# One part for tokens, attention and weight quantisation in a language-model block, with turns taken batch by batch

## The chip, the core and the metric

The kernel runs on one core of a Trainium2 chip. The metric is the device time of one execution in microseconds (us); the time that stands for a kernel is the median of its runs.

## What is computed

Two sequences of 1024 token ids go through one transformer block of width 512. Cut to what matters:

```
h = weight[x] + 2.0 * einsum('bsr,rd->bsd', lora_A[x], lora_B)
# attention: 16 heads of 32, causal, on the normalised h
q, k, v = split(einsum('btc,fc->btf', layernorm(h), W_qkv))
h = h + softmax(causal(q @ k.T / sqrt(32))) @ v @ W_out.T
# feed-forward of 1408, both operands of each product rounded to 8-bit floats by row
g, u = qlinear(layernorm(h), w_gate), qlinear(layernorm(h), w_up)   # out rows in down_reorder order
h = h + qlinear(silu(g) * u, w_down)
# qlinear: w_scale = max|row| / 448;  qw = fp8(W / w_scale);  y = qx * sx @ (qw * w_scale).T
```

## The kernel before

The program has three parts, one after the other, with a barrier between two of them.

**prepare** quantises the feed-forward weights and makes the tokens' inputs. `steps` (L211) runs over 26 weight tiles: 4 tiles of `w_down` (128 x 1408) and 11 each of `w_gate` and `w_up` (128 x 512). With every second weight tile (every one at the start and the end) goes one of the 16 token tiles of 128 tokens. A token tile needs two gathers by GpSimd (POOL): the embedding rows and the low-rank rows (L322). TensorE (PE) turns the low-rank rows (L527) and multiplies them by `lora_B` (L531), VectorE (DVE) adds and takes the statistics (L411 to L419), POOL makes the reciprocal root (L329, L332), DVE normalises (L425), PE turns the result (L538), and ScalarE (ACT) and DVE write its high and low part into `xT` (L490, L430), which holds both batches. A weight tile needs a row maximum, a scaling on ACT (L469), three rounding steps on DVE, a fourth on POOL (L341), PE transposes and a copy.

**attend** makes 8 turns: turn i is group i // 2 (four heads) of batch i % 2. In a turn the engines run 48 slots (12 steps of 4). The attention of turn i and the pieces of turn i + 1 are interleaved by a table of slots: pieces "k" before slot 0, "q" at slots 0 and 1, "v" and its transposes "vt" at slots 6, 9, 12, 14, for the first batch's turns also the next group's weights ("w", four pieces, slots 15 to 18), and from slot 19 the 48 score pieces "s" that find the row maxima. All pieces take their PSUM banks from one ring of three (`work`), in order: a piece waits until the piece three before it has been read out. `k` and `q` are copied by DMA into stacks that the scores read (L772). POOL adds up the probabilities (L687), one add per step; exponentials are on ACT (L1021). Before turn 0 the pieces of turn 0 run with nothing beside them. Every engine keeps its own order, written out by `turns` (L737). A PE instruction for slot n therefore also waits for all that stands ahead of it.

```
            for slot in range(NS * SLOTS):
                if before is not None and slot == finish_slot:
                    finish(*before)
                if now is not None:
                    attend_slot(*now, slot // SLOTS, slot % SLOTS)
                if ahead is not None:
                    for piece in AT[weights][slot]:
                        prepare(*ahead, piece, NUMBER[ahead[0], piece])
```

**feed** turns `W_out` (L1459), projects the attention output for each of 16 token tiles (L1442) and runs the feed-forward in a pipeline.

Of the kernel before, what the change touches and what calls it, by code (L numbers as in the profile page):

```python
# [22 lines left out]

# [38 lines left out]
SHIFT = 2.0 ** 20  # L62


def build(nc, x, tok_w, lora_a, lora_b, w_qkv, w_out, w_gate, w_up, w_down, up_idx, down_idx, out):

    h_dram = nc.dram_tensor("h_scratch", (NT, P, D), F32, kind="Internal").ap()
    attnT_dram = nc.dram_tensor("attnT_scratch", (G, P, B * S), F32, kind="Internal").ap()
    wguT_dram = nc.dram_tensor("wguT_scratch", (P, KC, 2 * I_FF), BF16, kind="Internal").ap()
# [3 lines left out]
    with ExitStack() as top:  # L73
        identf = top.enter_context(nc.sbuf_tensor("identf", [P, P], F32))
        identb = top.enter_context(nc.sbuf_tensor("identb", [P, P], BF16))
        onesf = top.enter_context(nc.sbuf_tensor("onesf", [P, HD], F32))
        xT = top.enter_context(nc.sbuf_tensor("xT", [P, 2, KC, B * S], F32R))

        w_rows = top.enter_context(nc.sbuf_tensor("w_rows", [P, KC, D], F32))

        flat = xT[:, :, :, :].rearrange("p a k n -> p (a k n)").bitcast(F32)
        ends = [0]
        for words in (KC * I_FF, NI * D // 2, NF * P):
            ends.append(ends[-1] + words)
        wguT, wdT, srow = (flat[:, i:j] for i, j in zip(ends, ends[1:]))
        feed_weights = (wguT.bitcast(BF16).rearrange("p (k n) -> p k n", k=KC),
                        wdT.bitcast(BF16).rearrange("p (k n) -> p k n", k=NI),
                        srow, w_rows[:, :, :])
        half = I_FF // 2
        scales = wscale_dram.to_broadcast([P, NF * P])  # L90
        feed_loads = [(feed_weights[0], wguT_dram),
                      (feed_weights[1], wdT_dram.rearrange("(k p) n -> p k n", p=P)),
                      (srow[:, 0:D], scales[:, 0:D])]
        for k in range(2):
            for y in range(2):
                to, begin = D + (2 * k + y) * half, D + y * I_FF + k * half
                feed_loads.append((srow[:, to:to + half], scales[:, begin:begin + half]))
        feed_loads.append((feed_weights[3], w_out.rearrange("(t p) n -> p t n", p=P)))
        w_qkv_groups = w_qkv.rearrange("(y g p) n -> y g p n", y=3, p=P)
# [23 lines left out]
def later(n, k):  # L123

    return not isinstance(n, int) or n >= k


def prepare(nc, ctx, identf, identb, onesf, xT, w_rows, w_qkv, x, tok_w, lora_a, lora_b, w_gate,
            w_up, w_down, down_idx, h_dram, wguT_dram, wdT_dram, wscale_dram):

    sb, ps, sem = allocators(nc, ctx, "prep")
    SLOTS = 4
    AHEAD = 2
    EARLY = 8
    didx = sb("didx", [P, NI], I32)  # L140
    gu_rows = sb("gu_rows", [P, SLOTS, D])
    down_rows = sb("down_rows", [P, KC, I_FF])
    scaled = sb("scaled", [P, 2, I_FF])
    magic = sb("magic", [P, 2, I_FF], U32)
    rounded = sb("rounded", [P, 2, I_FF], BF16)
    row_max = sb("row_max", [P, 2])
    row_scale = sb("row_scale", [P, 2])
    all_scales = sb("all_scales", [P, NF])
    row_rscale = sb("row_rscale", [P, 2])
    scale_rows = sb("scale_rows", [NF, P])  # L150
    wguT = sb("wguT", [P, KC, 2 * I_FF], BF16)
    wdT = sb("wdT", [P, NI, D], BF16)
    tok_ids = sb("tok_ids", [P, NT], I32)
    emb = sb("emb", [P, 2, D])
    lrow = sb("lrow", [P, 2, RANK])
    lrowT = sb("lrowT", [RANK, 2, P])
    lb = sb("lb", [RANK, D])
    hid = sb("hid", [P, 2, D])
    stats = sb("stats", [P, 2, 6])
    mean_var = sb("mean_var", [P, 2, 2])  # L160
    var_eps = sb("var_eps", [P, 2])
    rstd = sb("rstd", [P, 2])
    minus_half = sb("minus_half", [P, 1])
    eps = sb("eps", [P, 1])
    xn = sb("xn", [P, 2, D])
    wturned = [ps(f"wturned{u}", [P, 2048], BF16) for u in range(2)]
    turned = [ps(f"turned{u}", [P, D]) for u in range(2)]
    lora = ps("lora", [P, D])
    lturned = ps("lturned", [P, D])

    idx_in = sem("idx_in")
    gu_in = [sem(f"gu_in{k}") for k in range(SLOTS)]
    down_in = [sem(f"down_in{n}") for n in range(KC)]
    ident_made = sem("ident_made")
    row_max_made = sem("row_max_made")
    row_scale_made = sem("row_scale_made")
# [1347 lines left out]
```

## Time and profile before

| | |
|---|---|
| median of the runs | 969.47 us (968.24 to 970.54) |
| the profiled execution | 967.15 us; its span 965.4 us |
| PE, DVE, POOL, ACT busy | 80%, 67%, 53%, 43% of the span |
| prepare, first to last instruction | 0 to 157 us |
| attend before its first turn | 161 to 221 us |
| eight turns | 221 to 710 us |
| feed | 715 to 965 us |

A busy share says how long an engine worked, averaged over parts with different limits. Which engine sets the time of a part has to be read from the waits inside it.

### The profile page before, as it was taken

Reading aid. Unit: us, or ns where it says so; the run is one execution under the profiler, and the core shown is the slowest. Engines: PE = TensorE matmul, PEld = TensorE weight load, DVE = VectorE, ACT = ScalarE, POOL = GpSimd, SP = SyncE. Lnnn points to the kernel's source line nnn. Section 1 sums busy time; section 2 is a strip of 40 time slices with the busy share of each in tenths; the row PEclk is TensorE's granted clock in tenths of the full one; section 3 lists DMA queues with packets and bytes.
Section 4 is the critical chain, followed back from the end, with each engine's and each line's share of the span. In section 5 each row is a group of like instructions: output and inputs, shape, how many; then the busy total and the mean of one; then the engine's idle time right before and its main releaser. Section 6 shows DMA issues by size and latency. Waiting matters only on the chain. (4 is left out here: it accounts for less than half of the span.)

```text
span 965.4 us, 12118 instructions
## 1 busy us (share of the span) xinstructions
PE 774.3 (80%) x4197; PEld 449.8 (47%) x4197; DVE 645.7 (67%) x1038; ACT 418.4 (43%) x613; POOL 511.2 (53%) x373
## 2 busy tenths in 40 slices
PE   2545545799989999999999998997948888998864
PEld 0222223566556466565564664654323444454431
DVE  3999995192572852845638538276625999999993
ACT  2333332102524524335354253453615677667753
POOL 3968865103575743947557468474101365565542
PEclk9999996858999999999999999998959899999996
DMA  6324552504205015032070230580032112110000
GB/s 199 87 89 138 158 181 77 131 1 112 54 13 142 1 46 142 12 93 51 14 175 1 64 93 12 142 296 24 7 102 77 34 66 66 55 44 23 22 22 34
DMA packets 43823, 74.74 MB, mean 77 GB/s; under 512 B 9453, under 2 KB 20871, under 8 KB 43639
## 3 DMA queue, kind: packets, MB, share of 16 engines
q1 hardware_dynamic: 38375, 59.85, 20.9%
q0 software_dynamic: 5392, 14.16, 5.8%
q8 instruction: 33, 0.54, 0.3%
q14 instruction: 23, 0.19, 0.1%
HBM read 31.63 MB, written 16.92 MB: 50 GB/s over the span
## 5 line engine op out<-in xcount | busy, mean ns | idle before, releaser
L687 POOL TENSOR_TENSOR attn_probs<-attn_probs 128x2048 f32<-128x2048 f32 (+3 forms) x70 | 227.4, 3248 | 104.2 <-PE attn_outT L931 70.5
L1070 DVE TENSOR_REDUCE attn_part_max<-attn_work 128x1 f32<-128x512 f32 (+3 forms) x384 | 191.9, 547 | 98.8 <-PE attn_work L914 76.3
L1021 ACT ACTIVATE attn_probs<-attn_scoresT 128x1024 f32<-128x1024 f32 (+1 forms) x192 | 151.2, 811 | 132.3 <-PE attn_scoresT L973 103.7
L911 PE MATMUL attn_work<-attn_k_stack,attn_q_stack 96*128 96x512 f32 (+3 forms) x384 | 145.4, 440 | 17.1 <-DVE attn_part_max L1070 8.3
L888 PE MATMUL attn_work<-xT,attn_w 128*128 128x512 f32 x576 | 148.2, 412 | 1.3 <-DVE attn_w L1061 1.3
L970 PE MATMUL attn_scoresT<-attn_q_stack,attn_k_stack 98*128 98x512 f32 (+3 forms) x384 | 125.1, 401 | 4.8 <-DMA attn_q_stack<-attn_max_rows 3.1
L888 PEld LDWEIGHTS attn_work<-xT,attn_w 128*128 128x128 f32 x576 | 111.1, 198 | 31.6 <-issue 8.9
L911 PEld LDWEIGHTS attn_work<-attn_k_stack,attn_q_stack 96*128 96x128 f32 x384 | 77.5, 210 | 78.5 <-issue 41.0
L1453 PE MATMUL feed_gu<-xT,feed_xT 128*128 128x352 bf16 x512 | 84.1, 319 | 25.2 <-DVE feed_gu_sb L1357 25.2
L931 PE MATMUL attn_outT<-attn_probs,attn_v 128*32 128x512 f32 (+3 forms) x768 | 85.5, 518 | 2.4 <-ACT attn_probs L1021 1.1
L970 PEld LDWEIGHTS attn_scoresT<-attn_q_stack,attn_k_stack 98*128 98x128 f32 x384 | 72.8, 200 | 27.1 <-ACT attn_probs L1021 11.1
L1453 PEld LDWEIGHTS feed_gu<-xT,feed_xT 128*128 128x128 bf16 x512 | 48.8, 99 | 58.6 <-DVE feed_gu_sb L1357 33.1
L1056 DVE TENSOR_TENSOR attn_qk<-attn_work,attn_qk 128x512 fp32r<-128x512 f32 x32 | 22.1, 692 | 79.0 <-ACT attn_qk L991 79.0
L531 PE MATMUL prep_lora<-prep_lb,prep_lrowT 16*128 16x512 f32 x32 | 33.1, 1135 | 46.4 <-ACT prep_lrowT L486 46.4
L991 ACT ACTIVATE attn_qk<-attn_work 128x512 fp32r<-128x512 f32 x32 | 19.1, 597 | 106.1 <-PE attn_work L888 106.1
L914 PE MATMUL attn_work<-attn_mask_keys,identb 128*128 128x128 bf16 x256 | 62.1, 245 | 0.0
L1442 PE MATMUL feed_proj<-feed_woT,feed_attn_in 128*128 128x512 f32 x128 | 60.4, 616 | 1.6 <-DVE feed_h L1372 0.9
L1098 DVE RECIPROCAL attn_rdenom<-attn_rdenom 128x128 f32<-128x128 f32 x64 | 57.1, 925 | 6.0 <-ACT attn_rdenom L1041 5.9
L849 POOL TENSOR_TENSOR attn_go<-onesf 128x1 f32<-128x1 f32 x8 | 1.5, 192 | 109.9 <-DVE attn_qk L1056 109.9
L973 PE MATMUL attn_scoresT<-attn_mask_queries,identb 128*128 128x128 bf16 x256 | 58.7, 235 | 0.0
L1357 DVE SCALAR_TENSOR_TENSOR feed_gu_sb<-feed_gu,feed_x_scale,xT 128x1408 f32<-128x1408 f32 x32 | 53.7, 1678 | 4.8 <-PE feed_gu L1453 4.8
L1482 PE MATMUL feed_down<-xT,feed_tT 128*128 128x512 bf16 x176 | 44.6, 406 | 5.4 <-ACT feed_tT L1299 5.4
(117 smaller groups left out, 1183.1 us busy)
## 6 DMA issues: line engine op xcount, KB each, us to landing
attn_q_stack<-attn_qk SPq DMA_DIRECT2D x96, 128.0 KB, 3.2
attn_k_stack<-attn_qk POOLq DMA_DIRECT2D x64, 128.0 KB, 4.7
h_scratch<-prep_hid SPq DMA_DIRECT2D x16, 256.0 KB, 2.0
attn_k_stack<-attn_qk SPq DMA_DIRECT2D x32, 128.0 KB, 3.9
attnT_scratch<-attn_attnT SPq DMA_DIRECT2D x16, 256.0 KB, 2.4
feed_attn_in<-attnT_scratch SPq DMA_DIRECT2D x16, 256.0 KB, 2.8
feed_h_in<-h_scratch SPq DMA_DIRECT2D x16, 256.0 KB, 3.1
out_dram<-feed_y SPq DMA_DIRECT2D x16, 256.0 KB, 2.0
```

The lines of the kernel that those rows point to most:

```text
L687: eng.tensor_tensor(sums_at(s), sums_at(s), probs[:, PROBS_SLOT[s], :, 0:nq], ALU.add).then_inc(probs_added, 1)
L888: mm = pe.matmul(bank[:, :], w[:, y, wp, kc, :], xT[:, xp, kc, b * S + c * C:b * S + (c + 1) * C], start=(m == 0 and kc == 0), stop=(m == ...
L911: mm = pe.matmul(bank[:, 0:nk], q_stack[b][0:3 * HD, h, t * P:(t + 1) * P], k_stack[b][0:3 * HD, h, k0:k0 + nk], start=True, stop=not diag ...
L914: mm = pe.matmul(bank[:, nk - P:nk], identb[:, :], mask_keys[:, :], start=False, stop=True)
L931: mm = pe.matmul(outT[h * HD:(h + 1) * HD, q0 - c * C:q0 - c * C + nq], v[b][:, j, h * HD:(h + 1) * HD], probs[:, PROBS_SLOT[s], h, 0:nq], ...
L970: mm = pe.matmul(scoresT[hp][:, h2, 0:nq], k_stack[b][0:3 * HD + 2, h, j * P:(j + 1) * P], q_stack[b][0:3 * HD + 2, h, q0:q0 + nq], start= ...
L973: mm = pe.matmul(scoresT[hp][:, h2, 0:P], identb[:, :], mask_queries[:, :], start=False, stop=True)
L1021: act.activation(probs[:, PROBS_SLOT[s], hp * 2:hp * 2 + 2, 0:nq], scoresT[hp][:, :, 0:nq], ACT.Exp, scale=SM_SCALE).then_inc(probs_made, 1)
L1070: dve.tensor_reduce(part_max[:, k0 // C, h, t:t + 1], work[u][:, 0:nk], AX_X, ALU.max, negate=True).then_inc(work_free[u], 1)
L1098: dve.reciprocal(rdenom[:, cols], rdenom[:, cols]).then_inc(rdenom_made, 1)
L1442: mm = pe.matmul(proj[:, :], attn_in[:, u, k, :], woT[:, k, :], start=(k == 0), stop=(k == KC - 1))
L1453: mm = pe.matmul(gu[:, k, 0:GC], xT[:, m % 2, kc, :], wguT[:, kc, begin:begin + GC], start=(kc == 0), stop=(kc == KC - 1))
```

## The change

The first two parts become one. What it does:

- Turns go batch by batch: turn i is group i % 4 of batch i // 4. The split weights of a group (`w`, 1.5 MB) are made once, saved to memory (`save_w`) and read back for the second batch (`reload_w`). Group 0's weights are made first, group 1's before turn 0, groups 2 and 3's in turns 0 and 1.
- `xT` holds one batch. The first batch's eight token tiles come first, then the k and q pieces of turn 0, then the second batch's eight token tiles, whose turned values wait in `late` and are split into `xT` in turn 2 (pieces "xh", slots 15 to 18).
- The feed-forward weights are no longer quantised at the start. 19 units do it in turns 0 to 6: 11 units of 128 gate and 128 up rows (1024 wide, gathered by `down_reorder` order on POOL), and 8 half tiles of `w_down` (768 or 640 wide, loaded by SP). A unit has five stages at fixed slots (`UNIT_AT`). The four rounding steps of DVE and POOL become two DVE steps and one ACT step (`Abs`). The result of one unit goes through one staging buffer (`unit_stage`) to memory, in runs of 256 bytes.
- `W_out` is turned in the last turn, and the first four tiles of attention output and of `h` are loaded there; feed begins with its first projection.

```
...
+    for plan in ("ggg", "ggg", "ggg", "dg", "dg", "d", "d"):
...
+    UNIT_AT = [{"load": -18, "max": 2, "bar": 4, "round": 7, "turn": 10},
+               {"load": -16, "max": 3, "bar": 9, "round": 12, "turn": 15},
+               {"load": 9, "max": 11, "bar": 14, "round": 16, "turn": 18}]
...
+    front += [(0, "w", c) for c in range(KC)]
+    front += list(token_steps(0, QT))
+    front += [(0, kind, c) for kind in "kq" for c in range(NC)]
+    front += list(token_steps(QT, NT))
...
+            kind, at, part = UNITS[k]
+            if kind == "gu":
+                to = wguT_dram.rearrange("p k (y n) -> p (k y) n", y=2)[:, :, at * P:(at + 1) * P]
...
+            sp.dma_start(to, unit_stage[:, 0:unit_width(k)].rearrange("p (k c) -> p k c", c=P)
+                         ).then_inc(unit_stored, 16)
...
+        def gather_unit(k):
+            _, n, _ = UNITS[k]
+            if k == 0:
+                pool.wait_ge(didx_in, 16)
+            if k >= 2:
+                pool.wait_ge(unit_rounded_made, k - 1)
...
+                if c >= 1:
+                    act.wait_ge(unit_stored, 16 * c)
+                act.activation(unit_stage[:, 0:unit_width(c)], work[u][:, :].bitcast(BF16)[:, 0:unit_width(c)],
+                               ACT.Copy).then_inc(work_free[u], 1)
...
```

The places of the order that matter follow. ACT, from the exponentials of slots 4 and 5 to slot 16, in a turn without weight pieces, before: L1021 is an exponential, L1001 and L1005 copy v and vt.

```order
L1021 ACTIVATE attn_probs<-attn_scoresT 128x2x384 x2
L1001 ACTIVATE attn_qk<-attn_work 128x512
L1021 ACTIVATE attn_probs<-attn_scoresT 128x2x256 x2
L1001 ACTIVATE attn_qk<-attn_work 128x512
L1021 ACTIVATE attn_probs<-attn_scoresT 128x2x128
L1005 ACTIVATE attn_v<-attn_work 128x512
L1021 ACTIVATE attn_probs<-attn_scoresT 128x2x128
L1005 ACTIVATE attn_v<-attn_work 128x512
L1021 ACTIVATE attn_probs<-attn_scoresT 128x1024 x3
```

The end of the same stretch on ACT in turn 2 of the change: L952 is the exponential, L905 and L913 are a unit's "bar" stage (two copies and an `Abs`), L919 copies the turned unit out, L898 is "xh".

```order
L952 ACTIVATE attn_probs<-attn_scoresT 128x2x128
L884 ACTIVATE attn_v<-attn_work 128x512
L905 ACTIVATE late<-late,attn_row_rscale 128x512 x2
L913 ACTIVATE late<-late 128x1024
L898 ACTIVATE xT<-late 128x1024
L919 ACTIVATE w_rows<-attn_work 128x1024
L952 ACTIVATE attn_probs<-attn_scoresT 128x1024
L898 ACTIVATE xT<-late 128x1024
```

Unit stages now stand between exponentials that used to be neighbours, and before the copies that free the ring's banks.

DVE in turn 2 of the change, between the last "q" piece and the score pieces: L1015 to L1031 are the "max" stage, L1038 and L1044 the "round" stage. Before, no row stood there.

```order
L1015 TENSOR_REDUCE attn_row_max<-late 128x2
L1029 TENSOR_SCALAR attn_all_scales<-attn_row_max 128x2
L1031 RECIPROCAL attn_row_rscale<-attn_all_scales 128x2
L1038 SCALAR_TENSOR_TENSOR late<-late 128x1024
L1044 SCALAR_TENSOR_TENSOR late<-late 128x1024
L1015 TENSOR_REDUCE attn_row_max<-late 128x2
L1029 TENSOR_SCALAR attn_all_scales<-attn_row_max 128x2
L1031 RECIPROCAL attn_row_rscale<-attn_all_scales 128x2
L1038 SCALAR_TENSOR_TENSOR late<-late 128x1024
L1044 SCALAR_TENSOR_TENSOR late<-late 128x1024
```

The maximum of the turn's third unit stands ahead of the rounding of its second.

POOL in a turn of the change, from the end of the last turn's output (L650) on: L624 is a unit's gather, L396 an add of probabilities.

```order
L650 TENSOR_TENSOR attn_attnT<-attn_out_copy,attn_rdenom 128x512
L624 DMA late<-in_L_ffn_w_gate_dram,attn_didx 128x512
L624 DMA late<-in_L_ffn_w_up_dram,attn_didx 128x512
L396 TENSOR_TENSOR attn_probs<-attn_probs 128x4x256
L396 TENSOR_TENSOR attn_probs<-attn_probs 128x4x128
L396 TENSOR_TENSOR attn_probs<-attn_probs 128x2048 x3
L624 DMA late<-in_L_ffn_w_gate_dram,attn_didx 128x512
L624 DMA late<-in_L_ffn_w_up_dram,attn_didx 128x512
L624 DMA late<-in_L_ffn_w_gate_dram,attn_didx 128x512
L624 DMA late<-in_L_ffn_w_up_dram,attn_didx 128x512
L396 TENSOR_TENSOR attn_probs<-attn_probs 128x2048
```

Six gathers have come in among the adds, the first pair behind a wait for a unit's rounding.

## Rows read from the trace of the kernel before

**Rows 1.** Busy time by engine in turn 3; the first two columns are the stretch and its length.

```profile
418.00:479.00 61.00, 58.04 (x356) 35.41 (x355) 34.56 (x65) 25.43 (x36) 39.03 (x21) 1.00 0.25 62
```

**Rows 2.** Timeline of SP: start, length; L801, which stands once at each turn's end.

```profile
220.70 1.15 SPq L801 DMA_DIRECT2D attn_q_stack<-attn_max_rows  x2
...
285.99 2.08 SPq L801 DMA_DIRECT2D attn_q_stack<-attn_max_rows  x2
...
415.39 1.16 SPq L801 DMA_DIRECT2D attn_q_stack<-attn_max_rows  x2
...
476.40 1.16 SPq L801 DMA_DIRECT2D attn_q_stack<-attn_max_rows  x2
...
663.70 2.17 SPq L801 DMA_DIRECT2D attn_q_stack<-attn_max_rows  x2
```

**Rows 3.** Timeline of POOL: its first gather, then first and last of a tile's four.

```profile
4.46 1.23 POOL L322 DMA_INDIRECT prep_emb<-in_L_tok_weight_dram,prep_tok_ids  x1 [2.57 <-DMA prep_tok_ids<-in_x_dram]
...
107.04 0.33 POOL L329 TENSOR_TENSOR prep_var_eps<-prep_mean_var,prep_eps 128x1 f32<-128x1 f32 x1 [0.30 <-DVE prep_mean_var L419]
...
109.75 0.96 POOL L322 DMA_INDIRECT prep_lrow<-in_L_tok_lora_A_dram,prep_tok_ids  x1 [0.30 <-issue]
```

**Rows 4.** Groups of prepare by form: busy time, mean ns, idle time before them.

```profile
L531 PE MATMUL prep_lora<-prep_lb,prep_lrowT 16*128 16x512 f32 x32 | 33.1, 1135 | 46.4 <-ACT prep_lrowT L486 46.4
```

**Rows 5.** Timeline of PE before turn 0.

```profile
161.04 2.95 PE L895 MATMUL attn_work<-identf,w_rows 128*128 128x128 f32 x12 [5.27 <-PEq L100]
...
165.25 18.91 PE L888 MATMUL attn_work<-xT,attn_w 128*128 128x512 f32 x72 [1.26 <-DVE attn_w L1061]
...
191.60 0.45 PE L911 MATMUL attn_work<-attn_k_stack,attn_q_stack 96*128 96x128 f32 x1 [4.61 <-issue]
```

**Rows 6.** Timeline of turn 3, engine by engine.

```profile
429.51 1.51 ACT L1021 ACTIVATE attn_probs<-attn_scoresT 128x768 f32<-128x768 f32 x2
...
429.60 0.69 DVE L1056 TENSOR_TENSOR attn_qk<-attn_work,attn_qk 128x512 fp32r<-128x512 f32 x1 [2.76 <-ACT attn_qk L991]
...
434.66 1.28 POOL L858 TENSOR_TENSOR attn_attnT<-attn_out_copy,attn_rdenom 128x512 f32<-128x512 f32 x1
...
434.80 3.00 PE L888 MATMUL attn_work<-xT,attn_w 128*128 128x512 f32 x12
...
440.38 0.66 PE L901 MATMUL attn_work<-identf,attn_qk 128*128 128x128 f32 x4
...
442.25 0.33 PE L911 MATMUL attn_work<-attn_k_stack,attn_q_stack 96*128 96x128 f32 x1
```

**Rows 7.** Groups of feed by form: operations nearest to a unit's stages.

```profile
L1343 ACT ACTIVATE feed_x_bar<-feed_centred,feed_x_rstep 128x512 f32<-128x512 f32 x16 | 11.6, 723 | 3.0 <-DVE feed_x_rstep L1413 3.0
...
L1308 ACT ACTIVATE feed_t_grid<-feed_t_bar 128x1408 f32<-128x1408 f32 x16 | 22.0, 1377 | 0.5
...
L1299 ACT ACTIVATE feed_tT<-feed_turned 128x1408 bf16<-128x1408 bf16 x16 | 21.2, 1327 | 5.1 <-PE feed_turned L1470 5.1
...
L1390 DVE SCALAR_TENSOR_TENSOR feed_t_bar<-feed_t_grid,feed_t_bar 128x1408 f32<-128x1408 f32 x16 | 25.9, 1616 | 4.2 <-ACT feed_t_grid L1308 4.2
...
L1422 DVE TENSOR_REDUCE feed_t_max<-feed_t 128x1 f32<-128x1408 f32 x16 | 25.9, 1620 | 0.6
...
L1470 PE MATMUL feed_turned<-identb,feed_t_rounded 128*128 128x128 bf16 x176 | 13.0, 225 | 9.2 <-DVE feed_t_rounded L1396 8.4 <-ACT feed_xT L1335 0.8
```

**Rows 8.** DMA issues, with us to landing, and the hardware queue.

```profile
prep_emb<-in_L_tok_weight_dram,prep_tok_ids POOLq DMA_INDIRECT x16, 3.6
...
q1 hardware_dynamic: 38375, 59.85, 20.9%
```

**Rows 9.** Timeline of ACT in turn 4, which has weight pieces.

```profile
497.60 0.60 ACT L1001 ACTIVATE attn_qk<-attn_work 128x512 f32<-128x512 f32 x1 [5.54 <-DMA attn_k_stack<-attn_qk]
```

**Rows 10.** Timeline of PE at the start of feed: first two projections.

```profile
719.39 5.56 PE L1442 MATMUL feed_proj<-feed_woT,feed_attn_in 128*128 128x512 f32 x8 [0.69 <-ACT feed_woT L1292]
...
725.83 3.67 PE L1442 MATMUL feed_proj<-feed_woT,feed_attn_in 128*128 128x512 f32 x8 [0.88 <-DVE feed_h L1372]
```

More of the change, by code:

```diff
@@ L94, in build, with parts @@
[L94 to L99, printed above, removed]
+        def parts(words, *sizes):
+            ends = list(itertools.accumulate(sizes, initial=0))
+            assert ends[-1] <= 2 * KC * S
+            return [words[:, i:j] for i, j in zip(ends, ends[1:])]
@@ L656, in attend @@
-    AT = {weights: slots(weights) for weights in (False, True)}
+    LAST_SLOT = NS * SLOTS - 1
+    UNITS, UNITS_OF, UNIT_COLS = [], [], 0
+    CUT = 6 * P
+    PARTS = [(0, CUT), (CUT, I_FF)]
+    pairs, downs = iter(range(NI)), iter(range(KC))
+    for plan in ("ggg", "ggg", "ggg", "dg", "dg", "d", "d"):
+        first = len(UNITS)
+        for kind in plan:
+            if kind == "g":
+                UNITS.append(("gu", next(pairs), 0))
+            else:
+                n = next(downs)
+                UNITS += [("down", n, 0), ("down", n, 1)]
+        UNITS_OF.append(range(first, len(UNITS)))
@@ new lines, in scale_tiles, with token_steps @@
+    def scale_tiles(k):
+        return sum(1 for j in range(k + 1) if UNITS[j][0] == "gu" or UNITS[j][2] == 1)
+    ORDER = [[[] for _ in range(NS * SLOTS + 1)] for _ in range(TURNS + 1)]
+    def token_steps(begin, end):
+        for m in range(begin, end + 3):
+            if m == begin:
+                yield from ((None, "la", m), (None, "la", m + 1), (None, "lm", m))
+            if m + 2 < end:
+                yield None, "la", m + 2
+            if m + 1 < end:
+                yield None, "lm", m + 1
+            if begin <= m - 2 < end:
+                yield None, "tt", m - 2
+            if m < end:
+                yield None, "th", m
+                if m + EMBS < NT:
+                    yield None, "tg", m + EMBS
+            if begin <= m - 1 < end:
+                yield None, "tn", m - 1
+            if begin <= m - 3 < end and m - 3 < QT:
+                yield None, "tl", m - 3
@@ L861, in attend_slot, with token @@
[L861 to L870 removed]
+        pool.wait_ge(half_made, 2)
+        turns(prepare, attend_slot, finish, 8)
     @block.tensor
     def _(pe):
[L874 to L877 removed]
+        def token(kind, m):
+            u = m % 2
+            if kind == "la":
+                pe.wait_ge(emb_in[m % EMBS], m // EMBS * 32 + 32)
+                if m >= 1:
+                    pe.wait_ge(l_copied, m)
+                pe.transpose(lturned, lrow[:, m % LROWS, :], identf[:, :]).then_inc(l_turned, 1)
+            elif kind == "lm":
+                pe.wait_ge(l_copied, m + 1)
+                if m >= 2:
+                    pe.wait_ge(h_made, m - 1)
+                pe.matmul(lora[u], lrowT[:, u, :], lb, start=True, stop=True).then_inc(l_mm, 1)
+            else:
+                pe.wait_ge(xn_made, m + 1)
+                if m >= 2:
+                    pe.wait_ge(x_hi, m - 1)
+                if 2 <= m < QT + 2:
+                    pe.wait_ge(x_lo, m - 1)
+                for c in range(KC):
+                    mm = pe.transpose(turned[u][:, c * P:(c + 1) * P], xn[:, u, c * P:(c + 1) * P], identf[:, :])
+                mm.then_inc(x_turned, 1)
```

1182 lines of the change are left out of this document (568 added, 614 removed).

## The prediction

> **What bounds the kernel now.** I read the profile in this order: the timeline of SP for the marks that stand once per turn, the busy time by engine inside one turn, the timelines of the three engines around that turn's middle, and the groups and DMA issues for prices. The marks [rows 2] say that a turn without weight pieces lasts 61.0 us (415.39 to 476.40), one with them 65.3 (220.70 to 285.99), and the seven intervals together 663.70 - 220.70 = 443.0. Inside such a turn PE works 58.04 of 61.00 us at full clock, while DVE has 34.56, ACT 25.43 and POOL 39.03 [rows 1]. So the turns are PE's, with only 3 us of gaps; whatever is added on PE, or holds up what PE waits for, lengthens them. Before 220.70 it is different: quantising 26 weight tiles and making 16 token tiles lasts until 157 us with PE mostly waiting. There the bound is the chain over DVE, ACT and POOL, and nothing of attention lies beside it. The change takes weight work out of the place where PE waits and puts it where PE is full.
>
> The sum is made against the profiled execution, 967.15 us. The median of the runs shown, 969.47, is 2.3 above it, and I add that at the end.
>
> **A. Before the first turn.** The mark is 220.70 now [rows 2]. Afterwards:
> - POOL issues eight gathers first, from 4.46 at 1.23 each [rows 3], so until about 14.5. PE needs an identity that POOL casts behind them; it starts at about 15. Group 0's weight split costs 4.2 (161.04 to 165.25 [rows 5]): 19.2.
> - Eight token steps. What paces one without weight work is POOL: two gathers, two small operations and waits from 107.04 to 109.75 + 0.96 = 110.71, that is 3.67 [rows 3]. PE's share is less: 33.1 / 16 = 2.07 for the low-rank product [rows 4] and near 0.9 of transposes. I take 3.9 with handover, so 19.2 + 31.2 = 50.4, and 3.6 for the last tile's normalising, turning and splitting: 54.0.
> - k and q of turn 0 are four of the six pieces that last 18.91 together [rows 5]: 12.6, so 66.6.
> - Second batch: 4.7 to the first tile's end, four tiles with gathers at 3.9, four without at 3.0 (PE's share), so 99.0. The DMAs that write the q and k stacks lie beneath this; now PE waits for them ahead of its first score piece, the 4.61 at 191.60 [rows 5].
> - v is the other third of 18.91 with its transposes, and group 1's weights are split: 11.5 together, so 110.5.
> - Score pieces and maxima: 220.70 - 191.60 = 29.1 [rows 2, 5], so 139.6.
>
> This term is 139.6 - 220.7 = **-81**. Bounds: a step cannot be quicker than PE's 3.0 (12 steps x 0.9, -11); it may be 5.4 if gathers and DVE hold each other up (+20).
>
> **B. Turns 0 to 6.** A unit's stages occur nowhere in the trace before, so I price them by the feed's nearest operations, scaled from 1408 to 1024 columns [rows 7]: "max" 1620 ns x 0.727 = 1.2 plus two small ones, 1.65; "bar" two copies of 723 ns and an Abs of 1.0 us, 2.5; "round" two of 1.18, 2.4; copy out 0.97; a transpose 74 ns (13.0 us over 176). On PE alone, 11 units of 8 and 8 half tiles of 6 or 5 are 132 transposes, 9.8 us in all. If the other engines' stages hid entirely, that would be the cost. They do not, because they stand in order ahead of operations that PE waits for. I laid them into turn 3's timeline [rows 6]:
> - The exponentials of slots 4 and 5 run from 429.51 to 431.0. The two "max" stages stand on DVE behind the q piece of 429.60 and end at 431.95 and 433.6. ACT's first "bar" waits for the first of them and stands ahead of exponential 5, which moves from 431.0 to 435.3. PE needs it four slots later and stalls 1.0; the v piece of 434.80 ends at 438.8.
> - ACT then has v's copy, the second "bar" (to 441.9) and unit 1's copy out (to 442.95). POOL's gather for the third unit waits for the first rounding (437.0), lands near 441.9 by the 3.6 of an issue [rows 8], and its "max" stands on DVE ahead of the second rounding, which so ends at 446.0. PE has come to that unit's transposes (slot 15) at 442.4: a stall of 3.6.
> - Third "bar" 447.5, third rounding 450.0; PE is at slot 18 from 448.2 and stalls about 2. The first score piece, at 442.25 now, starts at 450.6, and the third waits for the third unit's copy, which waits until the second unit's store has landed: 8.6 to 11.5 late.
>
> The ring of three banks passes each such wait on to the piece behind; score pieces cannot make it up, since PE had 3 us of gaps in the turn. Price by turn over a bare 61.0: turns 0 and 1, three units +8.0 and the weight pieces +4.3 (65.3 - 61.0): +12.3 each. Turn 2, three units and "xh" (four copies on ACT, four subtractions on DVE, about 1.1 each, in the same slots): +14.5. Turns 3 and 4, two units: +8 each. Turns 5 and 6, one: +2.5 each. That is 427.0 + 60.1 = 487.1, against 443.0: **+44**. The weight pieces fall from three turns to two, and the wait of 5.54 for the k stack beside the weights' load [rows 9] goes; the bare 61.0 counts both. The four late gathers of the third slot pair hold POOL 5 us and delay an add of probabilities by about 4; it is covered by the exponentials' lead of some slots, so I cost it at nothing; without that cover it is 4 us in each of five turns, 20. Bounds of the term: +2.4 (only PE's own 9.8 and 2 x 4.3 over 427.0) and +64 (the late add uncovered).
>
> The store of a unit goes out in runs of 256 bytes, 1024 packets. The hardware queue's mean packet took 0.209 x 16 x 965.4 / 38375 = 0.084 us [rows 8], so 1024 over 16 engines take 5.4, with 2 around it 7.4 at most by that row; the low end is 2.4. I take 5, nearer to the middle since many present packets are short too. The Trainium skill, "DMA: Bandwidth & Descriptors", Specifications, says that line rate needs transfers of 512 B and that smaller ones cost a read-modify-write; if that doubled a packet's 0.084, the store would land after 12.8 us, and rival 4 gives the sum by it. No row of before shows such a store apart.
>
> **C. Last turn.** W_out's transposes enter it: as much work as the 4.2 of the weight split [rows 5], in a turn of 46 us where pieces no longer fill PE. **+1.5** (0 to 4.2).
>
> **D. Feed.** Its transposes (4.2) are gone from the start. But the first projection costs 5.56 against 3.67 for the second [rows 10], and that slow start stays: 4.2 - 1.9, **-2.5** with the DMA wait.
>
> Sum: -81 + 44 + 1.5 - 2.5 = -38; 967.15 - 38 = 929, and with 2.3: **931 us**.
>
> **The rivals.**
> 1. The forecast, 905 to 955 for itself: 0.60.
> 2. The stages hide. Exponentials run ahead by enough slots and DVE has 26 us free per turn [rows 1]. Then B is +2.4, and the sum -80: **890 us**. For it, three engines have room on average; against it, the order on ACT and DVE, which is fixed, and the wait for rscale inside it. 0.20.
> 3. Faster, but less: token steps at 5.4, or POOL's late add uncovered, 20 us either way: **951 us** or somewhat above. For it, DVE and POOL work on the same tiles closely together. 0.16. The Trainium skill, "GPSIMD Engine Reference", Specifications, says that GpSimd shares its SBUF interfaces with VectorE; that would work in this direction.
> 4. Slower than before. One staging buffer serves all units, so ACT's copy of unit n waits, with the exponentials behind it, for unit n - 1 to land. In five turns the second copy has about 3 us for that and the third (or the next) about 5.5. At landing time L the cost is 5 x (L - 3) + 5 x (L - 5.5): 31 us at the 7.4 of the row's bound (962 us), and the gain of 38 is gone at L = 8.1. At 12.8 it is 85 us, **1016 us**. Against it: these waits overlap stalls I have counted, and L must be near the upper end of its bounds or beyond. 0.04.
>
> **How the numbers follow.** The likeliest is the first, 931. Below 900 lies 0.13 of rival 2's 0.20 (890, with some stalls left it reaches 900 and more); above 955 lie 0.05 of rival 3 and rival 4. So 900 to 955 holds nearly 8 in 10. About 0.2% (2 us) is what a measurement of this kernel can tell from no change. Slower by more: 0.03, from rival 4 beyond L = 8.1; within 0.2%: 0.01; faster: 0.96, all the rest.
>
> **What would show it.** A: the first mark of the new maxima DMA near 139.6, with token tiles 3.9 apart on POOL; far off with steps over 5. B: marks 73, 73, 75, 69, 69, 63.5 and 63.5 us apart; PE waiting for DVE's rounding at a unit's transposes, ACT idle before exponential 5 for rscale. If turns 0 and 1 come in at 65 to 67, rival 2 holds. If ACT's copies out show waits of 5 us and more for DMA, rival 4 holds. D: the first projection still near 5.6. The prediction is wrong above all if the stalls at slots 9, 15 and 18 do not add up, since later slots may have slack that I took as used.

## The result: slower, 994.05 us against 968.86

The changed kernel took 994.05 us (992.13 to 995.91, 4 runs), the kernel before 968.86 in the same runs: a ratio of 1.026 (95% interval 1.023 to 1.029). The forecast was 931, the range 900 to 955. The loss is 25 us and the profiled span says the same, 990.3 against 965.4.

The timeline of SP, with the line that stands once at each turn's end (L564, which was L801 in [rows 2]):

```profile
132.56 1.16 SPq L564 DMA_DIRECT2D attn_q_stack<-attn_max_rows  x2
214.86 1.85 SPq L564 DMA_DIRECT2D attn_q_stack<-attn_max_rows  x2
300.21 2.01 SPq L564 DMA_DIRECT2D attn_q_stack<-attn_max_rows  x2
388.54 1.75 SPq L564 DMA_DIRECT2D attn_q_stack<-attn_max_rows  x2
468.37 1.94 SPq L564 DMA_DIRECT2D attn_q_stack<-attn_max_rows  x2
549.74 1.90 SPq L564 DMA_DIRECT2D attn_q_stack<-attn_max_rows  x2
620.57 1.16 SPq L564 DMA_DIRECT2D attn_q_stack<-attn_max_rows  x2
689.94 1.16 SPq L564 DMA_DIRECT2D attn_q_stack<-attn_max_rows  x2
```

The first mark came at 132.6 instead of 220.7, 88 us gained (81 forecast). From the last mark to the end it was 300.4 instead of 301.7 (1.0 less forecast). Between them lie 557.4 us where there were 443.0: 114 us lost, with 44 forecast. The turns take 82.3, 85.4, 88.3, 79.8, 81.4, 70.8 and 69.4 us.

Busy time by engine in two of these turns: stretch and length, then PE, weight loads, DVE, ACT and POOL, the granted clock, DMA share and GB/s:

```profile
388.50:468.40 79.90, 64.37 (x374) 39.13 (x374) 47.49 (x79) 33.35 (x47) 41.77 (x23) 0.89 0.33 90
...
620.60:689.90 69.30, 62.43 (x370) 37.65 (x372) 46.56 (x74) 29.93 (x44) 40.13 (x21) 0.95 0.24 60
```

[rows 1] had 58.04 of 61.00 for PE at a granted clock of 1.00. Now PE is idle for 15.5 of 79.9 us, and its busy time has grown by 6.3 although the unit transposes in it are 2.2. The rest is the granted clock, 0.89 on average here: 1.00 from 404 to 416 us and 0.50 from 427 to 433, behind the wait that is shown next. Full speed is the level of 2.4 GHz, half that of 1.2. What PE waited for, from the first mark to the last:

```profile
PE attn_work L778 <- DVE late L1044: 66.4, 19, 11.2
PE attn_work L790 <- DVE attn_neg_max_parts L1095: 16.1, 7, 4.2
```

L778 is a unit's transposes, L1044 the second operation of its rounding. The middle of turn 3 shows how such a wait of 11.2 comes about. First DVE:

```profile
407.82 0.96 DVE L1038 SCALAR_TENSOR_TENSOR late<-late 128x768 f32<-128x768 f32 x1 [1.94 <-ACT late L913]
408.82 4.14 DVE L1044 SCALAR_TENSOR_TENSOR late<-late 128x768 bf16<-128x768 f32 x1
423.79 1.22 DVE L1015 TENSOR_REDUCE attn_row_max<-late 128x2 f32<-128x1024 f32 x1 [10.83 <-DMA late<-in_L_ffn_w_up_dram,attn_didx]
...
425.33 0.81 DVE L1038 SCALAR_TENSOR_TENSOR late<-late 128x640 f32<-128x640 f32 x1
426.17 0.82 DVE L1044 SCALAR_TENSOR_TENSOR late<-late 128x640 bf16<-128x640 f32 x1
```

POOL in the same stretch:

```profile
408.64 3.51 POOL L396 TENSOR_TENSOR attn_probs<-attn_probs 128x1536 f32<-128x1536 f32 x1 [8.58 <-ACT attn_probs L952]
412.11 1.99 POOL L650 TENSOR_TENSOR attn_attnT<-attn_out_copy,attn_rdenom 128x512 f32<-128x512 f32 x1
414.25 1.06 POOL L624 DMA_INDIRECT late<-in_L_ffn_w_gate_dram,attn_didx  x1 [0.15 <-issue]
415.62 0.97 POOL L624 DMA_INDIRECT late<-in_L_ffn_w_up_dram,attn_didx  x1 [0.31 <-issue]
```

SP and PE:

```profile
415.77 0.49 SPq L488 DMA_DIRECT2D attn_w<-w_scratch  x1
```

```profile
427.14 0.69 PE L778 MATMUL attn_work<-identb,late 128*128 128x128 bf16 x5 [11.23 <-DVE late L1044]
...
430.81 1.01 PE L778 MATMUL attn_work<-identb,late 128*128 128x128 bf16 x8 [0.58 <-DVE late L1044]
```

Three things are to be seen. The rounding of 768 columns took 0.96 us for its first operation and 4.14 for its second: it began 0.18 us after an add on POOL and ended 0.8 us behind it. POOL's gathers for the third unit left behind that add and the normalising, at 414.25 to 416.59. And they landed only by 423.79, 7.2 us after they were issued, where [rows 8] had 3.6; at 415.77 the 1.5 MB read-back of the split weights was issued. The third unit's maximum waits for that landing on DVE, the second unit's rounding stands behind it, and PE, in order, waits for that. Then 8 transposes last 1.01 where a group of 8 in turn 0 took 0.61: they stand in the stretch with a granted clock of 0.50.

Turns 0 and 1 have no read-back, and their third gather did not meet it. There the wait at the second unit's transposes was 6.2 and 7.6 us; in turns 2, 3 and 4 it was 11.0, 11.2 and 10.7.

### The profile page after: what moved, and what is told of

The parts are those of the page before. It is cut to its first block and busy times, and to the rows that moved or that the text cites. A ratio compares the mean times of both kernels' runs of the same rounds, so it can differ in the third digit from the quotient of the medians.

```text
span 990.3 us, 11746 instructions
## 1 busy us (share of the span) xinstructions
PE 792.3 (80%) x4197; PEld 459.0 (46%) x4197; DVE 660.5 (67%) x971; ACT 435.8 (44%) x607; POOL 469.8 (47%) x356
## 5 line engine op out<-in xcount | busy, mean ns | idle before, releaser
L396 POOL TENSOR_TENSOR attn_probs<-attn_probs 128x2048 f32<-128x2048 f32 (+3 forms) x70 | 228.8, 3269 | 185.0 <-PE attn_outT L803 112.5
L952 ACT ACTIVATE attn_probs<-attn_scoresT 128x1024 f32<-128x1024 f32 (+1 forms) x192 | 151.4, 810 | 136.8 <-PE attn_scoresT L849 86.5
L765 PE MATMUL attn_work<-attn_k_stack,attn_q_stack 96*128 96x512 f32 (+3 forms) x384 | 152.2, 458 | 9.8 <-DVE attn_part_max L1082 8.6
L741 PE MATMUL attn_work<-xT,attn_w 128*128 128x512 f32 x576 | 152.5, 419 | 0.0
L846 PE MATMUL attn_scoresT<-attn_q_stack,attn_k_stack 98*128 98x512 f32 (+3 forms) x384 | 137.4, 434 | 7.7 <-ACT attn_probs L952 5.6
L765 PEld LDWEIGHTS attn_work<-attn_k_stack,attn_q_stack 96*128 96x128 f32 x384 | 82.4, 223 | 76.4 <-issue 41.2
L1452 PE MATMUL feed_gu<-late,feed_xT 128*128 128x352 bf16 x512 | 85.5, 322 | 24.3 <-DVE feed_gu_sb L1354 24.3
L803 PE MATMUL attn_outT<-attn_probs,attn_v 128*32 128x512 f32 (+3 forms) x768 | 90.1, 544 | 1.4 <-ACT attn_probs L952 1.1
L846 PEld LDWEIGHTS attn_scoresT<-attn_q_stack,attn_k_stack 98*128 98x128 f32 x384 | 79.0, 218 | 25.0 <-ACT attn_probs L952 14.2
L1452 PEld LDWEIGHTS feed_gu<-late,feed_xT 128*128 128x128 bf16 x512 | 49.4, 100 | 58.4 <-DVE feed_gu_sb L1354 31.8
L1441 PE MATMUL feed_proj<-late,xT 128*128 128x512 f32 x128 | 61.2, 622 | 16.2 <-PEq L96 15.4
L778 PE MATMUL attn_work<-identb,late 128*128 128x128 bf16 x132 | 13.6, 259 | 66.4 <-DVE late L1044 66.4
L868 ACT ACTIVATE attn_qk<-attn_work 128x512 fp32r<-128x512 f32 x32 | 19.1, 597 | 103.5 <-PE attn_work L741 103.5
```

The lines of the kernel that those rows point to most:

```text
L396: eng.tensor_tensor(sums_at(s), sums_at(s), probs[:, PROBS_SLOT[s], :, 0:nq], ALU.add).then_inc(probs_added, 1)
L741: mm = pe.matmul(bank[:, :], w[:, y, wp, kc, :], xT[:, xp, kc, c * C:(c + 1) * C], start=(m == 0 and kc == 0), stop=(m == 2 and kc == KC - 1))
L765: mm = pe.matmul(bank[:, 0:nk], q_stack[u][0:3 * HD, h, t * P:(t + 1) * P], k_stack[u][0:3 * HD, h, k0:k0 + nk], start=True, stop=not diag ...
L803: mm = pe.matmul(outT[h * HD:(h + 1) * HD, q0 - c * C:q0 - c * C + nq], v[i % 2][:, j, h * HD:(h + 1) * HD], probs[:, PROBS_SLOT[s], h, 0: ...
L846: mm = pe.matmul(scoresT[hp][:, h2, 0:nq], k_stack[u][0:3 * HD + 2, h, j * P:(j + 1) * P], q_stack[u][0:3 * HD + 2, h, q0:q0 + nq], start= ...
L952: act.activation(probs[:, PROBS_SLOT[s], hp * 2:hp * 2 + 2, 0:nq], scoresT[hp][:, :, 0:nq], ACT.Exp, scale=SM_SCALE).then_inc(probs_made, 1)
```

## The experiments

Theory: the turns lost what they lost to one chain, the third unit's gather (issued late, landing late) and VectorE's order behind it, made worse by VectorE and POOL excluding each other, and by the lower clock behind each stall. Rivals: the order of two stages alone; batch-by-batch turns as such; stages too many wherever they stand.

**Third unit's maximum behind the second unit's rounding.**

```
-               {"load": 9, "max": 11, "bar": 14, "round": 16, "turn": 18}]
+               {"load": 9, "max": 13, "bar": 14, "round": 16, "turn": 18}]
```

> Only the third unit's "max" stage moves, from slot 11 to slot 13, so that it stands behind the second unit's rounding on VectorE. Theory (what binds is the landing of the third unit's gather, 423.79 in turn 3, and the chain max, bar, round of 5 to 7 us behind it): the wait at the second unit's transposes falls from 6.2 to 11.2 us to under 2, but reappears at the third unit's; 985 to 992 us against 994. Rival (the order of the two stages on VectorE is the cause): the waits go altogether, 50 us less, about 945.

Measured: 994.43 us, 1.029 (1.025 to 1.033) of the kernel before. The time did not move. PE's waits of this kernel in turns 2 and 3:

```profile
348.15 1.01 PE L778 MATMUL attn_work<-identb,late 128*128 128x128 bf16 x8 [14.31 <-DVE late L1044]
...
429.14 1.01 PE L778 MATMUL attn_work<-identb,late 128*128 128x128 bf16 x8 [13.42 <-DVE late L1044]
```

The wait left the second unit and stood, whole, at the third. So the order of the two stages is not the cause. What fits is the theory: the third unit's data land late, and its maximum, scaling and rounding still follow. Even the 2 to 9 us that the theory gave it did not show.

**The third unit late in the turn.**

```
-               {"load": 9, "max": 11, "bar": 14, "round": 16, "turn": 18}]
+               {"load": 9, "max": 20, "bar": 23, "round": 26, "turn": 29}]
```

> The third unit's stages move from slots 11, 14, 16, 18 to 20, 23, 26, 29; its gather stays at slot 9. Theory (the third unit's chain has no time between landing and slot 18): in five turns the waits of 6 to 11 and 0.6 to 5 us at the transposes go, and with them the stretch at the lower clock behind them, about 4 us a turn; turns of 70 instead of 80 to 88, 930 to 945 us. Rival (rings, ScalarE and VectorE are as tight among the score pieces): the waits move to slot 29 and the maxima's end, over 975 us.

Measured: 996.65 us, 1.030 (1.022 to 1.038). The theory missed by over 50 us; the rival was right that the wait would move. Where it went, on DVE, POOL and PE in turn 0:

```profile
183.71 1.21 DVE L1038 SCALAR_TENSOR_TENSOR late<-late 128x1024 f32<-128x1024 f32 x1
184.96 5.40 DVE L1044 SCALAR_TENSOR_TENSOR late<-late 128x1024 bf16<-128x1024 f32 x1
```

```profile
183.82 10.91 POOL L396 TENSOR_TENSOR attn_probs<-attn_probs 128x2048 f32<-128x2048 f32 x2 [2.77 <-ACT attn_probs L952]
```

```profile
191.82 1.17 PE L765 MATMUL attn_work<-attn_k_stack,attn_q_stack 96*128 96x512 f32 x2 [6.87 <-DVE attn_part_max L1082]
```

L1044 fell beside an add again, took 5.40 us, and held up the score maxima behind it, which free PE's banks. That wait of 6.87 came in each of the five turns with three units. The waits at the unit's transposes fell from 66.4 to 14.8 us in all, those at score pieces rose from 8.4 to 45.1. Room on average was no room here: in each of the five turns the rounding met an add of POOL.

**The read-back later.**

```
-                half[W_SLOT].append((ahead + 1, "wl", 0))
+                half[24].append((ahead + 1, "wl", 0))
```

> The read-back of the 1.5 MB of split weights moves from slot 15 to slot 24. Theory (it stands in the DMA queues ahead of the third unit's gather): the gather lands 3 us after its issue instead of 6.3 to 7.2 in turns 2, 3 and 4, so 3.5 us less in each, 983 us against 994; turns 0, 1, 5 and 6 as they are. Rival (the gather is late because POOL issues it late, and the transfer only seems slow): 992 to 996.

Measured: 982.25 us, 1.017 (1.012 to 1.021), 12 us less, as expected. Turns 2, 3 and 4 went from 88.3, 79.8, 81.4 to 84.8, 76.0 and 78.0. The maximum of the third unit in turn 3 shows the landing:

```profile
417.44 1.22 DVE L1015 TENSOR_REDUCE attn_row_max<-late 128x2 f32<-128x1024 f32 x1 [6.86 <-DMA late<-in_L_ffn_w_up_dram,attn_didx]
```

POOL had issued its second gather by 414.21, so it landed 3.2 us later, not 7.2. About a tenth of the turns' loss was a transfer placed beside a gather.

**No units at all.** Two of the places of the edit are shown:

```
                 for stage, slot in at.items():
+                    if stage != "turn":
+                        continue
...
         def store_unit(k, n):
-            freed(sp, n)
+            sp.wait_ge(stage_set, 9)
```

> The 19 units do no work: no loads, maxima, scaling, rounding, transposes and copies; only their stores remain, of a constant tile, and the scales are constant, so the feed-forward result is not that of the reference. Theory (all that the turns lost is the units' and what follows from their waits): turns of 61 to 66 us as before, 557 us for seven becomes 442, total about 880. Rival (turns taken batch by batch, with the save and read-back of weights and the second batch's inputs, cost part of it themselves): 900 or more.

Measured: 890.52 us, 0.920 (0.915 to 0.924), between the theory's 880 and the rival's 900. Its turns are 67.6, 65.5, 68.6, 63.0, 62.6, 61.3 and 61.6 us, 450.2 together against 442 expected. Turns taken batch by batch, with their save and read-back, the second batch's inputs and the 19 stores that stayed, therefore cost 7 us over the 443.0 of before; the units cost 107 of the 114. Its turn 3:

```profile
337.11:400.10 62.99, 60.02 (x354) 36.34 (x353) 34.57 (x65) 25.29 (x36) 39.06 (x21) 0.96 0.37 95
```

The sums over the seven turns split that 107: PE was busy 461.5 us with units and 422.5 without, idle 95.9 and 27.7. Of the 39.0 us more busy time 9.8 are the transposes at full clock, as forecast; the other 29, by difference, are matmuls that ran at the lower clock. 68 are idle time.

**The first add on VectorE**, on top of the later read-back:

```
-    def added_by_vector(i):
-        return i == TURNS - 1
+    def added_by_vector(i, s):
+        return i == TURNS - 1 or s == 1
```

> On top of the later read-back (982 us): the first add of probabilities of each turn (128 x 1536), which ran on POOL while VectorE's first rounding went from 1.22 to 4.4 us, is done by VectorE. Theory (VectorE's operation with two SBUF inputs stands still while POOL works): that rounding ends 3 us earlier less the 1.6 us of the add itself, POOL's gather for the third unit leaves 3 to 4 us earlier, and the waits at the second and third units' transposes shrink by about 3 us in five turns; 965 to 970 us. Rival (the long rounding has another cause, or the add on VectorE takes as much as it frees): 978 to 986.

Measured: 968.50 us, 0.999 (0.997 to 1.001), 14 us less than with the later read-back alone, in the interval expected, and level with the kernel before. It was reached by another way than the one expected. In the five turns with three units the waits at the second unit's transposes shrank by 0.6 to 1.8 us, not by 3, and these turns became shorter by 0.6, 0.7, 4.2, 0.9 and 2.8. The last two turns, of which the theory had said nothing, gave 8.0 of the 17 us: 70.8 and 69.4 became 66.7 and 65.6. They have no third unit and no gather in the middle, so that only the exclusion can act there. The last of them:

```profile
598.54:664.15 65.61, 59.80 (x370) 36.27 (x373) 43.94 (x75) 29.93 (x44) 36.27 (x20) 1.00 0.26 63
```

DVE took on an add and its busy time still fell from 46.56 to 43.94. In the changed kernel the roundings of both units in this turn met adds of POOL. The second unit's:

```profile
646.29 2.85 DVE L1038 SCALAR_TENSOR_TENSOR late<-late 128x640 f32<-128x640 f32 x1 [1.29 <-ACT late L913]
649.17 1.77 DVE L1044 SCALAR_TENSOR_TENSOR late<-late 128x640 bf16<-128x640 f32 x1
```

```profile
646.09 4.17 POOL L396 TENSOR_TENSOR attn_probs<-attn_probs 128x1024 f32<-128x1024 f32 x2
```

With the first add on DVE the same two operations stand clear of POOL, though the first unit's still take 0.95 and 3.02 beside an add of 128x1024:

```profile
625.18 0.82 DVE L1038 SCALAR_TENSOR_TENSOR late<-late 128x640 f32<-128x640 f32 x1 [0.86 <-ACT late L913]
626.04 0.82 DVE L1044 SCALAR_TENSOR_TENSOR late<-late 128x640 bf16<-128x640 f32 x1
```

PE's longest wait for a rounding in this turn went from 3.14 to 1.54, and the granted clock from 0.95 to 1.00. Of the 3.8 us that the turn became shorter, 2.8 are busy time of PE, with as many matmuls (370), and 1.0 is idle time. In the turns with three units the first rounding no longer met an add, and its second operation took 1.22 instead of 4.41 (0.96 instead of 4.14 for a half tile).

**Filling PE's stall**, in the changed kernel as it was:

```
             elif kind == "uturn":
+                turn = [c in r for r in UNITS_OF].index(True)
+                if c == UNITS_OF[turn][1] and len(UNITS_OF[turn]) == 3:
+                    for _ in range(20):
+                        pe.matmul(bank[:, 0:C], q_stack[turn % 2][0:3 * HD, 0, 0:P],
+                                  k_stack[turn % 2][0:3 * HD, 0, 0:C], start=True, stop=True)
```

> In the changed kernel TensorE does 20 products of 512 columns, whose results are overwritten, ahead of the wait for the second unit's rounding in the five turns with three units; they fit in waits of 6 to 11 us. Theory (the idle stretch lowers the granted clock, and the matmuls after it at the lower clock cost 4 to 5 us a turn): the granted clock of these turns rises from 0.84 to 0.89 to over 0.93 and the total falls by 12 to 20, to 975 to 982. Rival (the excess of TensorE's busy time has nothing to do with the idle stretch): 994 or more, the clock as it was.

Measured: 996.22 us, 1.027 (1.023 to 1.032): no gain. The fill covered only part of the stall; in turn 3 this stayed:

```profile
427.45 0.71 PE L783 MATMUL attn_work<-identb,late 128*128 128x128 bf16 x5 [6.78 <-DVE late L1049]
```

The transposes behind it are as slow as before (0.71 for five, 0.69 without the fill). The granted clock of the five turns was 0.91, 0.88, 0.87, 0.91 and 0.90, above the 0.84 to 0.89 without the fill but short of the 0.93 expected, and the added products are part of that mean. The run does not tell what a fill of the whole stall would do. It shows that PE may carry 20 products more per turn (4.3 us in turn 3) without a longer turn: the five turns took 416.3 us together, 417.2 without the fill. The stall is the chain's.

**Five units before the first turn**, beside the second batch's token tiles, two per turn after that:

```
-    for plan in ("ggg", "ggg", "ggg", "dg", "dg", "d", "d"):
+    for plan in ("ggggg", "gg", "gg", "gg", "d", "d", "d", "d"):
```

> Five of the 19 units are done before the first turn, beside the second batch's token tiles; every turn then has two units at the slots of the first two. Theory (the third unit's late gather makes most of the stall): turns of 69 to 71 us as turns 5 and 6 were, with 4 more for weight pieces in turns 0 and 1, some 500 for seven instead of 557; the part before the first turn grows by 10 (132.6 to 143); 945 to 955 us. Rival (the units cost as much in front as in the turns): over 975.

Measured: 972.00 us, 1.004 (1.001 to 1.006), a gain of 22 over the changed kernel but 17 to 27 short of what was expected. Its turns sum to 510.3 (500 expected). The first mark is at 158.97, 26 us later instead of 10: that is 5.3 us a unit, no bargain against the 107 / 19 = 5.6 in the turns, except that it is the third unit that leaves.

Two turns of this run show what the lower clock costs by itself:

```profile
383.03:452.31 69.28, 62.42 (x366) 37.63 (x366) 46.57 (x74) 29.89 (x43) 40.12 (x21) 0.95 0.34 92
452.31:524.11 71.80, 64.92 (x366) 39.49 (x366) 46.57 (x74) 29.99 (x43) 40.16 (x21) 0.90 0.33 89
```

Both have 366 matmuls and the same waits of PE, the longest of 3.14 us at the second unit's transposes. Behind that wait the granted clock was 0.61 in the first (413.5 to 420.0 us) and 0.50 in the second (484.4 to 491.0). PE was busy 2.50 us longer, and the turn lasted 2.52 longer.

**The second unit's transposes at slot 18, and the later read-back**, on top (the read-back moves to slot 24 by the edit shown above):

```
-               {"load": -16, "max": 3, "bar": 9, "round": 12, "turn": 15},
+               {"load": -16, "max": 3, "bar": 9, "round": 12, "turn": 18},
```

> As the kernel with five units in front, and the second unit's transposes at slot 18 instead of 15 and the read-back at slot 24. Theory (the wait of 3.1 us at the second unit and the lower clock behind it are what turns 5 and 6 had over 61 + 1): turns of 63 to 65 us, 915 to 930 us, the fastest of all. Rival (the ring of three banks carries the delay on to the first score pieces all the same): within 5 us of the kernel with the second unit at slot 15.

Measured: 948.99 us, 0.978 (0.973 to 0.982): faster than both kernels, though not the 915 to 930 expected. Turns 3 to 6 went from 69.3 to 73.4 down to 66.4 to 68.0. The wait at the second unit shrank from 3.14 to 1.86, not to nothing. The two edits were not run apart; but turn 6, which has no read-back, went from 73.4 to 66.5, so that there the later transposes did it.

**The next turn's loads earlier**, slots 30 and 32 to 16 and 18:

```
-    UNIT_AT = [{"load": -18, "max": 2, "bar": 4, "round": 7, "turn": 10},
-               {"load": -16, "max": 3, "bar": 9, "round": 12, "turn": 18},
+    UNIT_AT = [{"load": -32, "max": 2, "bar": 4, "round": 7, "turn": 10},
+               {"load": -30, "max": 3, "bar": 9, "round": 12, "turn": 18},
```

> The fastest kernel so far (five units in front, second transposes at slot 18, late read-back) with the two gathers or loads of the next turn's units moved from slots 30 and 32 to 16 and 18 of the turn before. Theory (POOL's gathers at slots 30 and 32 push its adds to the turn's end, where VectorE's combination of the maxima, two SBUF inputs, stands still beside them and TensorE waits 4.3 us instead of 1.5): turns 1 and 2 lose 2.8 us each, 943 us against 949. Rival (those waits come from something else in turns with weight pieces): 947 to 951, the waits of 4.3 unchanged.

Measured: 945.70 us, 0.976 (0.972 to 0.981), in the same runs as the two kernels below. Its interval overlaps that of the kernel before it, so the total does not settle it; the rows do. At a turn's end in the changed kernel DVE had:

```profile
210.08 2.16 DVE L1089 TENSOR_TENSOR attn_neg_max<-attn_part_max 128x32 f32<-128x32 f32 x1
...
212.49 1.14 DVE L1095 TENSOR_TENSOR attn_neg_max_parts<-attn_neg_max,attn_neg_max_parts 128x32 f32<-128x32 f32 x1
```

and POOL's adds, pushed back by four gathers, ran beside them:

```profile
206.33 7.25 POOL L396 TENSOR_TENSOR attn_probs<-attn_probs 128x1536 f32<-128x1536 f32 x3
```

With the loads earlier the same two operations take:

```profile
226.28 0.46 DVE L1104 TENSOR_TENSOR attn_neg_max<-attn_part_max 128x32 f32<-128x32 f32 x1
...
226.98 0.19 DVE L1110 TENSOR_TENSOR attn_neg_max_parts<-attn_neg_max,attn_neg_max_parts 128x32 f32<-128x32 f32 x1
```

PE's longest wait for them fell from 4.3 to 1.5, and the first three turns from 71.6, 75.1, 74.1 to 69.7, 71.6 and 71.8.

**The first add on VectorE as well**, the edit of above on this kernel.

> The same, and the first add of probabilities of each turn on VectorE. Theory (VectorE and POOL exclude each other in operations with two SBUF inputs): 3 to 4 us less in each of seven turns, as turns 5 and 6 of the earlier trial showed, so turns of 62 to 63 us and 920 to 928 us. Rival (with the second unit's transposes at slot 18 the long rounding is already covered): 938 to 943.

Measured: 937.73 us, 0.965 (0.960 to 0.969): 8 less, half of what was expected, between the theory's interval and the rival's. Turns 3 and 4 are 64.9 instead of 68.0 and 66.4. Turn 2 became longer, 73.4 instead of 71.8: PE waited 3.9 us in it for ACT's copy of a unit, where it had waited 1.2. That half of the gain was covered already, as the rival has it, fits the total but was not tested apart.

**The first units' gathers ahead of k and q in front.**

```
+    front += [(None, "uload", k) for k in FRONT_UNITS[:2]]
     front += [(0, kind, c) for kind in "kq" for c in range(NC)]
-    front += [(None, "uload", k) for k in FRONT_UNITS[:2]]
```

> The same, and the first two units' gathers stand ahead of the k and q pieces in the part before the first turn, where VectorE waited 7.4 us for them to land. Theory (that wait delays the whole second batch's tokens): the first mark comes 5 to 7 us sooner (160 to 154) and the total is 5 to 7 us less than the kernel before it. Rival (q and k copies and their stacks set that place anyway): within 2 us.

Measured: 927.65 us, 0.956 (0.952 to 0.959): the fastest, 41 us under the kernel before and 66 under the changed one. The first mark is at 152.46, 6.3 sooner, as expected; the rest of the 10 is within the spread between the two kernels' later turns (66.0 and 66.8 against 64.9 and 65.3). A turn of it:

```profile
428.56:493.49 64.93, 59.38 (x366) 36.12 (x366) 43.95 (x75) 29.68 (x43) 36.30 (x20) 1.00 0.37 99
```

## Why the prediction was wrong, step by step

- **A, before the first turn, right.** -88 against -81. POOL's eight gathers ended at 14.0 (14.5 forecast). k and q began at 49.9 (54.0 forecast), the second batch's tokens were done by 93.7 (99.0), the score pieces began at 103.5 (110.5) and took the 29 us forecast. Token steps came 3.3 to 3.5 us apart on POOL in the first batch but for one of 5.3, 3.66 on average, not 3.9. The first two:

```profile
21.36 0.19 POOL L611 TENSOR_TENSOR attn_var_eps<-attn_mean_var,attn_eps 128x1 f32<-128x1 f32 x1 [5.31 <-DVE attn_mean_var L995]
...
24.71 0.20 POOL L611 TENSOR_TENSOR attn_var_eps<-attn_mean_var,attn_eps 128x1 f32<-128x1 f32 x1
```

- **B, the turns, wrong: +114 instead of +44.** This term carries the whole miss. The chain was the one forecast (the third unit's gather, PE waiting at slots 15 and 18) but the sizes were not: 3.6 and about 2 us were forecast for the two waits, 6.2 to 11.2 and 0.6 to 5.1 came. That the third maximum stood ahead of the second rounding set only where the wait stood, as the first experiment showed. Three sub-steps failed.
 The first rounding was priced at 2.4 from [rows 7]; it took 5.6 (1.23 + 4.41), or 5.1 for a half tile, beside POOL's add, in every turn. Moving the first add to VectorE, which also freed the second rounding in the last two turns, gave 4 us in each of turns 5 and 6 and 14 us in all.
 The third gather was given the 3.6 of [rows 8]; it took 7.2 in turn 3, beside the read-back. That was worth 12 us over turns 2 to 4. I had counted the weights' load as a wait saved [rows 9] and did not ask what the new transfer would meet.
 The clock was not priced at all. With PE idle for 3 to 11 us in the middle of a turn, matmuls behind ran at the lower clock: 29 us in seven turns.
 Turn by turn, against the kernel without units, the units cost 14.7, 19.9, 19.7, 16.8, 18.8, 9.5 and 7.7 us, where the prediction had 8 for a turn of three and 2.5 for the last two. (One "d" is two half tiles: turns 3 and 4 have three units and turns 5 and 6 two, where the text said two and one. Turns 3 and 4 had the price of three all the same; the last two were priced 12 us too low.) Of the 62 us between the price of 45 and the 107, the clock is 29; the stalls are the rest. The remaining 8 us of the miss are in the turns without units, 450.2 where the prediction had 442.1 with weight pieces and "xh" counted.
- **POOL's four gathers "at nothing"** was wrong in turns 0 and 1: they pushed the adds onto DVE's last operations, and PE waited 4.2 instead of 1.5 there.
- **C and D, right in sum by luck**: -1.3 against -1.0. The last turn, up to PE's last work in it, became 2.1 us shorter (40.4 to 38.3) where +1.5 was forecast. W_out's transposes found room in it, and its granted clock rose from 0.86 to 0.91. From there to the end it took 0.7 us more, where -2.5 was forecast: the first projection stayed slow, as forecast (6.02, 5.56 before), but PE waited 15.4 us ahead of it, as long as it had before with W_out's transposes in between (11.0, 3.65 and 0.7):

```profile
743.66 6.02 PE L1441 MATMUL feed_proj<-late,xT 128*128 128x512 f32 x8 [15.42 <-PEq L96]
```

- **The rivals.** Rival 2 (stages hide) is refuted by every run with units in the turns. Rival 4 named the right sign by the wrong mechanism: the store of a unit landed in 3.3 us at the median, and ACT's copy out waited for PE, not for a store. The rows of the changed kernel's DMA issues (us to landing last) and of ACT's waits:

```profile
wguT_scratch<-w_rows SPq DMA_DIRECT2D x11, 256.0 KB, 3.3
```

```profile
ACT w_rows L919 <- PE attn_work L778: 14.6, 7, 3.0
```

 The Trainium skill, "DMA: Bandwidth & Descriptors", Specifications, has transfers under 512 B pay a read-modify-write; the landing of 12.8 us that I made of it did not occur. Rival 3 held the right mechanism in one clause, DVE and POOL on the same tiles, and gave it 20 us in all. The Trainium skill, "GPSIMD Engine Reference", Specifications, speaks of contention for the shared SBUF interfaces with VectorE instructions that have two SBUF inputs. The rows agree: reductions and reciprocals with one input, and subtractions with one input in PSUM, kept their time beside POOL's adds (the subtraction took 0.69 us on average in both kernels), operations with both inputs in SBUF went from 1.22 to 4.41 and from 0.19 to 1.14. In the kernel before DVE had two such operations in a turn without weight pieces, 0.65 us together. I read that rule as a mild slowdown; for these pairs it is one after the other. The trace of before did hold a sign of it, which I passed over: POOL's operation on one column, beside DVE's two with two inputs from SBUF, took 1.94, where the first three of its kind had taken 0.55 to 0.57.

```profile
859.87 1.94 POOL L1264 TENSOR_TENSOR feed_rstd<-feed_var_eps,feed_minus_half 128x1 f32<-128x1 f32 x1
```

```profile
858.12 1.61 DVE L1390 SCALAR_TENSOR_TENSOR feed_t_bar<-feed_t_grid,feed_t_bar 128x1408 f32<-128x1408 f32 x1
859.77 1.62 DVE L1396 SCALAR_TENSOR_TENSOR feed_t_rounded<-feed_t_grid,feed_t_bar 128x1408 bf16<-128x1408 f32 x1
```

Open: the price of the lower clock over all seven turns. No run removed the clock's fall without removing the stall, and the 29 us are a difference of busy times. In a turn with two units it cost what PE's busy time grew by (2.5 us, the two turns shown above); in one with three units it may be partly hidden in the waits that follow.

## What to carry to other kernels

Before work is moved onto VectorE inside a loop, list its operations with two SBUF inputs and lay them beside POOL's elementwise work: each such pair ran one after the other here (1.22 us became 4.41), and a time read in a part where POOL is quiet does not hold. A table entry that loads late on behalf of one consumer holds up everything behind it in order on three engines; spread units so that no load in a turn has its consumer in the same turn. Reordering or postponing the third unit's stages gave nothing here. The 66 us between the changed kernel and the fastest came in steps: 22 from taking the third unit out of the turns, 23 from the second unit's later transposes with the later read-back, 3 from earlier loads (within the noise of the totals), 8 from the first add on VectorE and 10 from the gathers ahead of k and q.

## What was not expected of the hardware

An operation of DVE with both inputs in SBUF, begun 0.2 us after an add of POOL, ended 0.8 us after that add (408.82 + 4.14 against 408.64 + 3.51), and POOL's next operation was then longer itself, 1.99 where it takes 1.28 alone [rows 6]. Moving an add of 128 x 1536 from POOL to DVE lowered DVE's busy time in the last of the seven turns by 2.6 us: the add took 1.76 on DVE, and the roundings stood beside POOL for less.
